# Two attention layers on eight cores: the first layer's last pair and the small products in plain float32

## The chip, the cores and the metric

The kernel runs on the eight NeuronCores of one Trainium2 chip, one image of the batch on each; the cores don't talk to each other. The time is device microseconds of the slowest core. Engines: PE (TensorE, matrix products; PEld is its weight load), ACT (ScalarE), DVE (VectorE), POOL (GpSimd) and SP (SyncE, which issues the DMAs). Each engine works through its own instructions strictly in order; semaphores tie them together.

## What is computed

Two layers for an image x of 128 channels by 1024 positions. The second gets the first's z as its x.

```python
# layer 0, N = 1024, C = 128
theta, phi, g = conv1x1(x, ...)
scores = einsum('bcn,bcm->bnm', theta, phi)
attn = softmax(scores, axis=-1)
y = einsum('bnm,bcm->bnc', attn, g)
y = y.reshape(B, C, H, W)                 # reinterpreted, not transposed
z = (1.0 - w) * x + w * conv1x1(y, wz_w, wz_b)
# layer 1, q and k have 16 rows
q, k, v = Wq z + bq, Wk z + bk, Wv z + bv
att = softmax(q^T k / sqrt(16), axis=-1)
out = gamma * einsum('bcj,bij->bci', v, att)
result = Wf concat([out, z]) + bf
```

## The kernel before

The 1024 rows of each attention matrix are cut into 8 tiles of 128 (`k`, `j`), two tiles make a pair of 256 (`p`, `b`, four pairs; `LAST` is pair 3). Each engine has an order written out by hand as a string (`PE_ORDER`, `ACT_ORDER`, `DVE_ORDER`, `POOL_ORDER`), and `run` calls a small function for each word of it. An instruction waits on semaphores inside that function, and what stands behind it in the string waits too.

Most products are made with the fp32r type. To keep float32's precision each operand is split in two parts, `hi` (rounded) and `lo` (what is left), and `three` issues hi x hi, hi x lo and lo x hi. The `hi` part is made by ACT, the `lo` part by DVE (for some weights both by POOL). A few products and the transposes use plain float32.

**First layer.** For tile k: `s0 k h` makes the scores of half h in one of two score buffers; DVE takes the maximum (`max0`) and a bias, ACT the exponential with the sum of its row (`exp0`). `turn k bank` transposes four 128x128 blocks of the probabilities into a bank of PSUM (L406). `hi k bank` (ACT, L588) and `lo k bank` (DVE, L733) split them into `pt_hi` and `pt_lo`. `pv0 p c` multiplies them with `g_hi`, `g_lo` (L416 to L418, 256 columns), six products in each of four chunks c. The result is turned the wrong way round, so ACT takes it (`take`), PE turns it back (`yT`, L435), ACT scales it by the inverse sums (`yh`) and DVE makes the low part (`yl`). `z p` is the product with the weights wz, DVE adds the residual share (`zd`), ACT and DVE split it (`zh`, `zl`). From z come `qk p` (queries and keys in one product; ACT's `low`, then DVE's `k` and `q`) and `v p` (`vh`, `vl`). For pair 3, qk is made from y directly with the merged weights wqz, on top of a residual part (`qkr`).

**Second layer.** `s1 j h` makes scores, again in two buffers; `s1 j 0` waits for the exponential of tile j-2 (`exp1`). DVE's `max1 j` and ACT's `exp1 j` follow. For the first quarter (tiles 8 and 9 in `turn`, pair b = 0) the probabilities are turned, split and multiplied with v (`pv1 0 c`), and divided by their sums at the end (`f 0`, `fc`, `om`, `oa`). For the other three pairs only the maximum and the sum are kept: `log b` and POOL's `shift b` make a row that `rows b` and ACT's `row b` put into the queries, then `ls b c` makes the scores again, already transposed and shifted, ACT's `le b c` takes the exponential, `lh` and `ll` split it, and `pv1 b c` multiplies it with v. `f b` adds the share of z, `out b` takes the result, SP stores it.

`stay n w` issues n products of no use, 256 columns each, into the accumulator; it waits for the semaphore that says that the accumulator is free (w=1: for the values of v, as v 3 is made there).

## Time and profile before

| what | us |
|---|---|
| time, median of 2 runs (lowest, highest) | 85.44 (84.32, 86.56) |
| the profiled execution, time | 83.85 |
| its span on the slowest core (the cores: 79.2 to 81.4) | 81.4 |
| PE busy | 75.5 |
| DVE busy | 62.6 |
| ACT busy | 56.3 |
| POOL busy | 18.6 |

All rows below are of the slowest core, core 3. A time at the head of a row is in microseconds from the start of its span; the whole program takes 2.45 us more than the span. Busy PE time is not PE at its peak, as the ends of its instructions are modelled: the distance from one start to the next tells more.

### The profile page before, as it was taken

How to read it: one execution, taken by the hardware profiler on the slowest of the kernel's cores; microseconds unless marked ns; L12 is line 12 of the kernel's file. 1: busy time of each engine (PE TensorE's matmuls, PEld its weight loads, DVE VectorE, ACT ScalarE, POOL GpSimd, SP SyncE). 2: the span in 40 equal slices, each digit the busy share in tenths (PEclk: the TensorE clock that was granted, in tenths of full speed). 3: DMA queues.
4: the chain of work that ended last, by engine and by line, in shares of the span. 5: the costliest groups of instructions: out<-in, count | busy, mean ns of one | idle time of the engine just before them, and what ended most of it. 6: DMA issues, size and time to landing. Idle time of an engine off the chain costs nothing.

```text
span 81.4 us, 1602 instructions; the slowest of 8 cores (79.2 to 81.4 us)
## 1 busy us (share of the span) xinstructions
PE 75.5 (93%) x524; PEld 69.9 (86%) x524; DVE 62.6 (77%) x137; ACT 56.3 (69%) x118; POOL 18.6 (23%) x43
## 2 busy tenths in 40 slices
...
DMA packets 1590, 2.27 MB, mean 28 GB/s; under 512 B 176, under 2 KB 1200, under 8 KB 1584
## 3 DMA queue, kind: packets, MB, share of 16 engines
...
HBM read 1.66 MB, written 0.52 MB: 27 GB/s over the span
## 4 chain that ended last, share of the span: by engine, by line
PE 56%; issue 26%; DVE 5%; DMA 4%; POOL 4%; ACT 1%; SPq 0%; DVEq 0%; POOLq 0%
PE trans L406 5%; PE scores L304 5%; PE scores L306 5%; PE scores L305 5%; DMA x_raw<-x_tiles_dram 4%; PE trans L517 4%; PE misc L543 2%; PE misc L545 2%; PE misc L544 2%; PE accum L543 2%; PE accum L545 2%; PE accum L544 2%; PE accum L418 2%; PE accum L416 2%; PE accum L417 2%
## 5 line engine op out<-in xcount | busy, mean ns | idle before, releaser
L733 DVE TENSOR_TENSOR pt_lo<-trans,pt_hi 128x512 fp32r<-128x512 f32 x20 | 13.5, 684 | 1.8 <-ACT pt_hi L588 1.7
L588 ACT ACTIVATE pt_hi<-trans 128x512 fp32r<-128x512 f32 x20 | 11.5, 598 | 3.9 <-PE trans L406 3.6
L718 DVE TENSOR_REDUCE neg_max<-scores 128x1 f32<-128x1024 f32 x8 | 9.8, 1224 | 2.3 <-PE scores L306 2.1
L406 PE MATMUL trans<-ident,probs 128*128 128x128 f32 x80 | 11.1, 273 | 0.0
L406 PEld LDWEIGHTS trans<-ident,probs 128*128 128x128 f32 x80 | 9.2, 140 | 1.2 <-issue 0.3
L774 DVE TENSOR_REDUCE neg_max<-scores 128x1 f32<-128x1024 f32 x8 | 9.6, 1216 | 0.6 <-PE scores L491 0.6
L416 PE MATMUL accum<-pt_hi,g_hi 128*128 128x256 f32 x32 | 9.7, 303 | 0.0
L580 ACT ACTIVATE probs<-scores,exp_bias 128x1024 f32<-128x1024 f32 x8 | 9.0, 1121 | 0.8 <-DVE exp_bias L724 0.7
L418 PE MATMUL accum<-pt_hi,g_lo 128*128 128x256 f32 x32 | 9.0, 283 | 0.0
L417 PE MATMUL accum<-pt_lo,g_hi 128*128 128x256 f32 x32 | 9.0, 282 | 0.0
L786 DVE TENSOR_TENSOR pt_lo<-late_full,pt_hi 128x512 fp32r<-128x512 f32 x12 | 8.0, 686 | 0.2
L641 ACT ACTIVATE late_full<-trans 128x512 f32<-128x512 f32 x12 | 7.1, 600 | 0.1
L898 POOL TENSOR_TENSOR shift<-neg_max,log_sum 128x2 f32<-128x2 f32 x3 | 0.7, 245 | 27.6 <-ACT log_sum L629 27.6
L304 PE MATMUL scores<-x_hi,theta_hi 128*128 128x512 f32 x16 | 7.0, 438 | 0.0
L491 PE MATMUL scores<-k_op,q_op 128*128 128x512 f32 x16 | 6.1, 430 | 0.9 <-ACT probs L624 0.9
L306 PE MATMUL scores<-x_hi,theta_lo 128*128 128x512 f32 x16 | 6.8, 423 | 0.0
L305 PE MATMUL scores<-x_lo,theta_hi 128*128 128x512 f32 x16 | 6.7, 421 | 0.0
L624 ACT ACTIVATE scores<-scores,neg_max 128x1024 f32<-128x1024 f32 x6 | 6.6, 1100 | 0.0
L417 PEld LDWEIGHTS accum<-pt_lo,g_hi 128*128 128x128 f32 x32 | 6.1, 191 | 0.0
L416 PEld LDWEIGHTS accum<-pt_hi,g_hi 128*128 128x128 f32 x32 | 6.1, 191 | 0.0
L418 PEld LDWEIGHTS accum<-pt_hi,g_lo 128*128 128x128 f32 x32 | 6.1, 190 | 0.0
L312 PE MATMUL scores<-warm_ones 128*128 128x256 f32 x17 | 5.1, 442 | 1.0 <-DVE warm_ones L668 1.0
...
## 6 DMA issues: line engine op xcount, KB each, us to landing
...
```

Of the source, the lines that this page charges most:

```text
L304: nc.tensor.matmul(dst, hi_l, hi_r, start=start, stop=False)
L305: nc.tensor.matmul(dst, hi_l, lo_r, start=False, stop=False)
L306: return nc.tensor.matmul(dst, lo_l, hi_r, start=False, stop=stop)
L406: last = nc.tensor.transpose(trans[:, bank, tile(n)], probs[:, k % 2, tile(4 * bank + n)], ident[:, :])
L416: nc.tensor.matmul(result0, g_hi[:, tile(n)], pt_hi[:, p % 2, n, :], start=(n == 0), stop=False)
L417: nc.tensor.matmul(result0, g_hi[:, tile(n)], pt_lo[:, p % 2, n, :], start=False, stop=False)
L418: last = nc.tensor.matmul(result0, g_lo[:, tile(n)], pt_hi[:, p % 2, n, :], start=False, stop=(n == KT - 1))
L580: nc.scalar.activation(probs[:, k % 2, :], scores[:, k % 2, :], ACT.Exp, bias=exp_bias[:, k:k + 1], accum_out=row_sum[:, k:k + 1]).then_in ...
L588: nc.scalar.activation(pt_hi[:, p % 2, 4 * bank:4 * bank + 4, tile(i)], trans[:, bank, :].rearrange("p (n q) -> p n q", n=4), ACT.Copy).th ...
L718: nc.vector.tensor_reduce(neg_max[:, k:k + 1], scores[:, k % 2, :], AX.X, ALU.max, negate=True).then_inc(max_ready, 1)
L733: nc.vector.tensor_tensor(pt_lo[at], trans[:, bank, :].rearrange("p (n q) -> p n q", n=4), f(pt_hi[at]), ALU.subtract).then_inc(pt_lo_read ...
L774: nc.vector.tensor_reduce(neg_max[:, KT + j:KT + j + 1], scores[:, j % 2, :], AX.X, ALU.max, negate=True).then_inc(max_ready, 1)
```

## The change

- The last pair of the first layer is multiplied the other way round: the turned probabilities are the weights and g is what streams (`pvy i c`, `pv_last`), for each of its two tiles i in two halves c, in plain float32, 16 products of 128 columns. The result needs no turning: `yT 3`, `take 3`, `yh 3` and `yl 3` go, ACT scales it straight out of PSUM (`yl i` in ACT's order, `last_y`).
- The probabilities of that pair (tiles 6 and 7) and of the second layer's turned quarter (tiles 8 and 9) are no longer split: one copy for each bank (`cp k`), bank 0 by ACT, bank 1 by DVE. `pv1 0` becomes eight plain float32 products.
- z, q/k, v, and the share of z in the result (`f`) become one plain float32 product each (v: two) instead of `three`; their splits by ACT, DVE and POOL go, those of the weights too. `last_qk` is cut in two (`qkl i`).
- ACT copies g and v in full (`g_full`, `v_full`); GpSimd splits both (`g_parts`, `v_parts`), since pv0 0 to 2 and pv1 1 to 3 still use `three` terms.
- The orders of all engines are new from there on; `stay` stands in other places with other counts (4, 4, 5, 1, 1), and in its first place waits for the first tile's y. `zd 3` stands behind `max1 0`. `cp 9` stands before `max1 4` where `lo 9 1` stood behind `max1 5`.

```diff
@@ -50,10 +51,10 @@
     "theta 2, g 2, theta 3, s0 2 0, s0 2 1, turn 0 0, turn 0 1, g 3, s0 3 0, s0 3 1, turn 1 0, turn 1 1, s0 4 0, s0 "
     "4 1, turn 2 0, pv0 0 0, pv0 0 1, pv0 0 2, turn 2 1, pv0 0 3, turn 3 0, s0 5 0, s0 5 1, yT 0, turn 3 1, pv0 1 0, "
     "s0 6 0, s0 6 1, turn 4 0, turn 4 1, z 0, pv0 1 1, s0 7 0, s0 7 1, turn 5 0, turn 5 1, pv0 1 2, pv0 1 3, setup, "
-    "turn 6 0, turn 6 1, pv0 2 0, yT 1, pv0 2 1, qk 0, turn 7 0, pv0 2 2, pv0 2 3, turn 7 1, z 1, yT 2, pv0 3 0, pv0 "
-    "3 1, pv0 3 2, z 2, pv0 3 3, qk 1, v 0, yT 3, qkr, qk 2, v 1, s1 0 0, stay 1 0, qk 3, z 3, stay 10 0, s1 0 1, v "
-    "2, s1 1 0, s1 1 1, v 3, s1 2 0, s1 2 1, turn 8 0, turn 8 1, s1 3 0, s1 3 1, stay 7 1, turn 9 0, stay 1 1, s1 4 "
-    "0, f 0, s1 4 1, turn 9 1, stay 1 1, s1 5 0, s1 5 1, pv1 0 0, rows 1, pv1 0 1, s1 6 0, s1 6 1, ls 1 0, ls 1 1, "
+    "turn 6 0, turn 6 1, pv0 2 0, yT 1, pv0 2 1, qk 0, turn 7 0, pv0 2 2, pv0 2 3, turn 7 1, z 1, yT 2, pvy 0 0, pvy "
+    "0 1, qk 1, pvy 1 0, z 2, pvy 1 1, v 0, qkr, qk 2, v 1, qkl 0, s1 0 0, qkl 1, z 3, v 2, stay 4 0, s1 0 1, s1 1 "
+    "0, s1 1 1, v 3, stay 4 1, s1 2 0, s1 2 1, turn 8 0, turn 8 1, s1 3 0, s1 3 1, stay 5 1, turn 9 0, stay 1 1, s1 "
+    "4 0, f 0, s1 4 1, turn 9 1, stay 1 1, s1 5 0, s1 5 1, pv1 0 0, rows 1, pv1 0 1, s1 6 0, s1 6 1, ls 1 0, ls 1 1, "
     "pv1 0 2, f 1, s1 7 0, pv1 0 3, ls 1 2, s1 7 1, ls 1 3, rows 2, pv1 1 0, ls 2 0, f 2, pv1 1 1, ls 2 1, pv1 1 2, "
     "pv1 1 3, ls 2 2, ls 2 3, rows 3, pv1 2 0, ls 3 0, f 3, ls 3 1, pv1 2 1, ls 3 2, pv1 2 2, ls 3 3, pv1 2 3, pv1 3 "
     "0, pv1 3 1, pv1 3 2, pv1 3 3"
...
@@ -61,24 +62,22 @@
 ACT_ORDER = (
     "x 0, ahi, x 1, thh 0, x 2, thh 1, gh 0, gh 1, exp0 0, thh 2, gh 2, thh 3, exp0 1, hi 0 0, hi 0 1, gh 3, exp0 2, "
     "hi 1 0, hi 1 1, hi 2 0, exp0 3, hi 2 1, hi 3 0, take 0, exp0 4, hi 3 1, yh 0, exp0 5, hi 4 0, hi 4 1, exp0 6, "
-    "hi 5 0, zh 0, hi 5 1, exp0 7, take 1, hi 6 0, yh 1, hi 6 1, low 0, hi 7 0, take 2, hi 7 1, yh 2, zh 1, zh 2, "
-    "take 3, low 1, yh 3, vh 0, low 2, vh 1, low 3, zh 3, vh 2, exp1 0, vh 3, exp1 1, hi 8 0, hi 8 1, exp1 2, hi 9 "
-    "0, exp1 3, fc 0, log 1, hi 9 1, exp1 4, row 1, exp1 5, le 1 0, le 1 1, log 2, exp1 6, le 1 2, lh 1 2, row 2, le "
-    "1 3, lh 1 3, le 2 0, exp1 7, log 3, le 2 1, out 1, le 2 2, row 3, le 2 3, le 3 0, le 3 1, lh 3 1, le 3 2, lh 3 "
-    "2, le 3 3, lh 3 3, out 2, out 3"
+    "hi 5 0, hi 5 1, exp0 7, take 1, cp 6, yh 1, low 0, cp 7, take 2, yh 2, low 1, yl 0, low 2, yl 1, low 3, vh 0, "
+    "vh 1, vh 2, exp1 0, vh 3, exp1 1, cp 8, exp1 2, cp 9, exp1 3, fc 0, log 1, exp1 4, row 1, exp1 5, le 1 0, le 1 "
+    "1, log 2, exp1 6, le 1 2, lh 1 2, row 2, le 1 3, lh 1 3, le 2 0, exp1 7, log 3, le 2 1, out 1, le 2 2, row 3, "
+    "le 2 3, le 3 0, le 3 1, lh 3 1, le 3 2, lh 3 2, le 3 3, lh 3 3, out 2, out 3"
 )
 DVE_ORDER = (
-    "xl 0, alo, hb 0, xl 1, thl 0, xl 2, thl 1, wg, wu, hb 1, gs, wzf, max0 0, u 0, gl 0, bias 0, u 1, gl 1, max0 1, "
-    "thl 2, u 2, bias 1, thl 3, gl 2, max0 2, lo 0 0, bias 2, lo 0 1, u 3, inv 0, max0 3, lo 1 0, gl 3, lo 1 1, wqk, "
-    "bias 3, max0 4, lo 2 0, bias 4, lo 2 1, lo 3 0, max0 5, inv 1, bias 5, lo 3 1, yl 0, max0 6, lo 4 0, bias 6, zd "
-    "0, inv 2, lo 4 1, max0 7, bias 7, lo 5 0, lo 5 1, zl 0, setupd, lo 6 0, inv 3, yl 1, lo 6 1, lo 7 0, k 0, q 0, "
-    "zd 1, lo 7 1, yl 2, zl 1, zd 2, zl 2, k 1, q 1, yl 3, vl 0, k 2, q 2, zd 3, k 3, q 3, zl 3, max1 0, max1 1, vl "
-    "1, vl 2, vl 3, max1 2, lo 8 0, inv 4, max1 3, lo 8 1, lo 9 0, max1 4, max1 5, lo 9 1, max1 6, lh 1 0, lh 1 1, "
-    "ll 1 0, om 0, ll 1 1, max1 7, ll 1 2, ll 1 3, lh 2 0, ll 2 0, lh 2 1, oa 0, ll 2 1, lh 2 2, lh 2 3, ll 2 2, lh "
-    "3 0, ll 2 3, ll 3 0, ll 3 1, ll 3 2, ll 3 3"
+    "xl 0, alo, hb 0, xl 1, thl 0, xl 2, thl 1, wg, wu, hb 1, gs, wzf, max0 0, u 0, bias 0, u 1, max0 1, thl 2, u 2, "
+    "bias 1, thl 3, max0 2, lo 0 0, bias 2, lo 0 1, u 3, inv 0, max0 3, lo 1 0, lo 1 1, wqk, bias 3, max0 4, lo 2 0, "
+    "bias 4, lo 2 1, lo 3 0, max0 5, inv 1, bias 5, lo 3 1, max0 6, lo 4 0, bias 6, zd 0, inv 2, lo 4 1, max0 7, "
+    "bias 7, lo 5 0, lo 5 1, setupd, cp 6, inv 3, k 0, q 0, cp 7, zd 1, k 1, q 1, zd 2, k 2, q 2, k 3, q 3, max1 0, "
+    "zd 3, max1 1, max1 2, cp 8, inv 4, max1 3, cp 9, max1 4, max1 5, max1 6, lh 1 0, lh 1 1, ll 1 0, om 0, ll 1 1, "
+    "max1 7, ll 1 2, ll 1 3, lh 2 0, ll 2 0, lh 2 1, oa 0, ll 2 1, lh 2 2, lh 2 3, ll 2 2, lh 3 0, ll 2 3, ll 3 0, "
+    "ll 3 1, ll 3 2, ll 3 3"
 )
 POOL_ORDER = (
-    "gb, res 0, res 1, res 2, res 3, resl, wqk, late, shift 1, shift 2, shift 3"
+    "gb, g 0, g 1, g 2, g 3, res 0, res 1, res 2, res 3, v 0, v 1, v 2, v 3, shift 1, shift 2, shift 3"
 )
 
 
...
-                    pe.wait_ge(v_ready, PAIRS)
+                    pe.wait_ge(v_copied, PAIRS)
                 else:
-                    pe.wait_ge(accum_drained, PAIRS)
+                    pe.wait_ge(y_ready, 2 * LAST + 1)
                 for _ in range(count):
                     nc.tensor.matmul(result0, warm_ones[:, :], warm_ones[:, :].unsqueeze(1).broadcast_to([P, 2, P]),
...
+            def pv_last(i, c):
+
+                if c == 0 and i == 0:
+                    pe.wait_ge(accum_drained, LAST)
+                elif c == 0:
+                    take_bank(("y", LAST))
+                pe.wait_ge(*copied(FIRST_WHOLE + i, c))
+                for n in range(4 * c, 4 * c + 4):
+                    last = nc.tensor.matmul(y_bank(i), pt_whole[:, LAST % 2, n, tile(i)], g_full[:, tile(n)], start=(n == 0), stop=(n == KT - 1))
+                last.then_inc(pv_done, 1)
...
             def z(p):
                 dst = take_bank(("z", p))
-                pe.wait_ge(wz_ready, 3)
+                pe.wait_ge(wz_ready, 1)
                 pe.wait_ge(y_ready, 2 * p + 2)
-                three(dst, wz[:, 0, :], wz[:, 1, :], y_hi[:, pair(p)], y_lo[:, pair(p)]).then_inc(z_made, 1)
+                nc.tensor.matmul(dst, wz_full[:, :], y_full[:, pair(p)], start=True, stop=True).then_inc(z_made, 1)
 
             def last_qk_residual():
 
                 dst = take_bank(("qk", LAST))
-                pe.wait_ge(wqk_ready, 9)
-                pe.wait_ge(last_residual_ready, 2)
-                three(dst, wqk[:, 0, :], wqk[:, 1, :], last_residual[:, 0, :], last_residual[:, 1, :], stop=False)
-
-            def last_qk():
-
-                pe.wait_ge(wqz_ready, 2)
-                pe.wait_ge(y_ready, 2 * PAIRS)
-                three(group_bank(("qk", LAST)), wqz[:, 0, :], wqz[:, 1, :], y_hi[:, pair(LAST)], y_lo[:, pair(LAST)],
-                      start=False).then_inc(qk_made, 1)
+                pe.wait_ge(wqk_ready, 7)
+                pe.wait_ge(residual_ready, PAIRS)
+                nc.tensor.matmul(dst, wqk, residual[:, pair(LAST)], start=True, stop=False)
+
+            def last_qk(i):
+
+                t = 2 * LAST + i
+                pe.wait_ge(setup_drained, 3)
+                pe.wait_ge(y_ready, t + 1)
+                last = nc.tensor.matmul(group_bank(("qk", LAST))[:, tile(i)], wqz_full[:, :], y_full[:, tile(t)], start=False,
+                                        stop=(i == 1))
+                if i == 1:
+                    last.then_inc(qk_made, 1)
 
             def qk(p):
-                if p == LAST:
-                    last_qk()
-                    return
                 dst = take_bank(("qk", p))
-                pe.wait_ge(wqk_ready, 9)
-                pe.wait_ge(z_lo_ready, p + 1)
-                three(dst, wqk[:, 0, :], wqk[:, 1, :], z_hi[:, pair(p)], z_lo[:, pair(p)]).then_inc(qk_made, 1)
+                pe.wait_ge(wqk_ready, 7)
+                pe.wait_ge(z_drained, p + 1)
+                nc.tensor.matmul(dst, wqk, z_full[:, pair(p)], start=True, stop=True).then_inc(qk_made, 1)
 
             def v(p):
                 dst = v_bank(p)
                 if p < 2:
-                    pe.wait_ge(pt_lo_ready, 2 * (KT - 1) + p + 1)
+                    pe.wait_ge(*copied(KT - 1, p))
                 elif p < LAST:
-                    pe.wait_ge(v_ready, p - 1)
+                    pe.wait_ge(v_copied, p - 1)
                 else:
-                    pe.wait_ge(accum_drained, PAIRS)
-                pe.wait_ge(wv_ready, 2)
-                pe.wait_ge(z_lo_ready, p + 1)
+                    pe.wait_ge(y_ready, 2 * LAST + 1)
+                pe.wait_ge(setup_drained, 3)
+                pe.wait_ge(z_drained, p + 1)
                 for i in range(2):
-                    t = 2 * p + i
-                    last = three(dst[:, tile(i)], z_hi[:, tile(t)], z_lo[:, tile(t)], wv[:, 0, :], wv[:, 1, :])
+                    last = nc.tensor.matmul(dst[:, tile(i)], z_full[:, tile(2 * p + i)], wv_full[:, :], start=True, stop=True)
                 last.then_inc(v_made, 1)
...
-                    pe.wait_ge(pt_lo_ready, 2 * (KT + 2 * TURNED - 1) + n + 1)
+                    pe.wait_ge(*copied(KT + 2 * TURNED - 1, n))
...
             def f_part(b):
-                pe.wait_ge(wf2_ready, 2)
-                pe.wait_ge(z_lo_ready, b + 1)
+                pe.wait_ge(rest_loaded, 16)
+                pe.wait_ge(z_drained, b + 1)
                 if b < TURNED:
 
                     pe.wait_ge(*drained(users(None)[-1]))
@@ -527,27 +554,31 @@
                     for i in range(2):
                         at = KT + 2 * b + i
                         nc.tensor.transpose(misc[:, tile(i)], r_inv[:, at:at + 1].broadcast_to([P, P]), ident[:, :])
-                    three(misc[:, PAIR:HALF], wf2[:, 0, :], wf2[:, 1, :], z_hi[:, pair(b)], z_lo[:, pair(b)]).then_inc(f_made, 1)
+                    nc.tensor.matmul(misc[:, PAIR:HALF], wf2, z_full[:, pair(b)], start=True, stop=True).then_inc(f_made, 1)
                 else:
                     pe.wait_ge(row_ready, b - TURNED + 1)
-                    three(result1(b), wf2[:, 0, :], wf2[:, 1, :], z_hi[:, pair(b)], z_lo[:, pair(b)], stop=False)
+                    nc.tensor.matmul(result1(b), wf2, z_full[:, pair(b)], start=True, stop=False)
 
             def pv1(b, c):
-                pe.wait_ge(v_ready, PAIRS)
                 if b < TURNED:
-                    pe.wait_ge(pt_lo_ready, 2 * (KT + 2 * b + 1) + c // 2 + 1)
-                else:
-                    pe.wait_ge(*hi_of(b, c))
-                    pe.wait_ge(late_lo_ready, chunk(b, c) + 1)
+                    pe.wait_ge(v_copied, PAIRS)
+                    pe.wait_ge(*copied(KT + 2 * b + 1, c // 2))
+                    for n in range(2 * c, 2 * c + 2):
+                        last = nc.tensor.matmul(result1(b), v_full[:, tile(n)], pt_whole[:, b % 2, n, :], start=(n == 0), stop=(n == KT - 1))
+                    last.then_inc(pv_done, 1)
+                    return
+                pe.wait_ge(v_lo_ready, PAIRS)
+                pe.wait_ge(*hi_of(b, c))
+                pe.wait_ge(late_lo_ready, chunk(b, c) + 1)
                 for n in range(2 * c, 2 * c + 2):
-                    nc.tensor.matmul(result1(b), v_hi[:, tile(n)], pt_hi[:, b % 2, n, :], start=(b < TURNED and n == 0), stop=False)
+                    nc.tensor.matmul(result1(b), v_hi[:, tile(n)], pt_hi[:, b % 2, n, :], start=False, stop=False)
                     nc.tensor.matmul(result1(b), v_hi[:, tile(n)], pt_lo[:, b % 2, n, :], start=False, stop=False)
                     last = nc.tensor.matmul(result1(b), v_lo[:, tile(n)], pt_hi[:, b % 2, n, :], start=False, stop=(n == KT - 1))
                 last.then_inc(pv_done, 1)
...
+            def whole_copy(k):
+
+                act.wait_ge(trans_ready, 2 * k + 1)
+                nc.scalar.activation(whole(k, 0), trans[:, 0, :].rearrange("p (n q) -> p n q", n=4), ACT.Copy).then_inc(pt_act_copied, 1)
+
+            def last_y(i):
+
+                t = 2 * LAST + i
+                act.wait_ge(pv_done, CHUNKS * LAST + 2 * (i + 1))
+                act.wait_ge(r_inv_ready, PAIRS)
+                made = nc.scalar.activation(y_full[:, tile(t)], y_bank(i), ACT.Copy, scale=r_inv[:, t:t + 1])
+                made.then_inc(y_ready, 1)
+
...
-                act.wait_ge(pv_done, CHUNKS * (PAIRS + b - 1))
+                act.wait_ge(pv_done, CHUNKS * (PAIRS + b - 1 if b == LAST else LAST))
...
+            def whole_copy(k):
+
+                dve.wait_ge(trans_ready, 2 * k + 2)
+                nc.vector.tensor_copy(whole(k, 1), trans[:, 1, :].rearrange("p (n q) -> p n q", n=4)).then_inc(pt_dve_copied, 1)
...
+            def g_parts(p):
+
+                pool.wait_ge(g_copied, p + 1)
+                nc.gpsimd.tensor_copy(g_hi[:, pair(p)], g_full[:, pair(p)]).then_inc(g_hi_ready, 1)
+                pool.wait_ge(g_hi_ready, p + 1)
+                nc.gpsimd.tensor_tensor(g_lo[:, pair(p)], g_full[:, pair(p)], f(g_hi[:, pair(p)]), ALU.subtract).then_inc(g_lo_ready, 1)
+
+            def v_parts(p):
+
+                pool.wait_ge(v_copied, p + 1)
+                nc.gpsimd.tensor_copy(v_hi[:, pair(p)], v_full[:, pair(p)]).then_inc(v_hi_ready, 1)
+                pool.wait_ge(v_hi_ready, p + 1)
+                nc.gpsimd.tensor_tensor(v_lo[:, pair(p)], v_full[:, pair(p)], f(v_hi[:, pair(p)]), ALU.subtract).then_inc(v_lo_ready, 1)
 
```

## Rows read from the trace of the kernel before

**Rows 1.** Stretches: busy us (count) of PE, PEld, DVE, ACT, POOL; clock; DMA.
```profile
17.50:30.00 12.50, 12.50 (x92) 11.48 (x90) 11.19 (x28) 9.55 (x21) 6.19 (x10) 1.00 0.01 2
...
52.00:60.00 8.00, 7.06 (x49) 5.99 (x48) 7.92 (x12) 7.27 (x15) 0.00 (x0) 1.00 0.00 0
...
66.00:76.00 10.00, 9.84 (x78) 9.30 (x78) 9.02 (x18) 9.57 (x21) 0.78 (x3) 1.00 0.08 28
```

**Rows 2.** Chain that ended last (start us, us, what): PE spacing.
```profile
17.50 0.87 PE trans L406 x8
...
24.58 0.12 PE accum L416
```

**Rows 3.** Timeline: from the last pair to the second layer's scores.
```profile
48.34 0.58 ACT L610 ACTIVATE qk_low<-misc,rest 128x256 fp32r<-128x256 f32 x1
...
48.88 0.39 ACT L615 ACTIVATE v_hi<-trans 128x256 fp32r<-128x256 f32 x1
...
49.64 0.57 ACT L610 ACTIVATE qk_low<-scores,rest 128x256 fp32r<-128x256 f32 x1 [0.37 <-PE scores L306]
...
50.55 0.49 DVE L759 SCALAR_TENSOR_TENSOR k_op<-scores,rest,qk_low 64x256 fp32r<-64x256 f32 x1
...
51.14 0.47 PE L491 MATMUL scores<-k_op,q_op 128*128 128x512 f32 x1
```

**Rows 4.** Timeline: the second layer's maxima, exponentials and scores.
```profile
51.80 2.34 DVE L774 TENSOR_REDUCE neg_max<-scores 128x1 f32<-128x1024 f32 x2
...
54.16 0.38 ACT L615 ACTIVATE v_hi<-accum 128x256 fp32r<-128x256 f32 x1
...
54.31 0.73 PE L491 MATMUL scores<-k_op,q_op 128*128 128x512 f32 x2 [0.94 <-ACT probs L624]
...
55.08 1.22 DVE L774 TENSOR_REDUCE neg_max<-scores 128x1 f32<-128x1024 f32 x1
...
58.19 1.28 DVE L733 TENSOR_TENSOR pt_lo<-trans,pt_hi 128x512 fp32r<-128x512 f32 x2
...
59.38 2.35 DVE L774 TENSOR_REDUCE neg_max<-scores 128x1 f32<-128x1024 f32 x2
...
60.67 1.12 ACT L624 ACTIVATE scores<-scores,neg_max 128x1024 f32<-128x1024 f32 x1
```

**Rows 5.** Timeline: from exp1 5 to the last result.
```profile
62.33 1.09 ACT L624 ACTIVATE scores<-scores,neg_max 128x1024 f32<-128x1024 f32 x1
...
71.26 0.41 PE L502 MATMUL misc<-ident_r,shift_cols 128*128 128x128 f32 x2
...
78.75 0.48 ACT L660 ACTIVATE o_sb<-misc,f_bias 128x256 f32<-128x256 f32 x1 [1.98 <-PE misc L545]
```

**Rows 6.** Timeline of PE's weight loads (start us, us): two plain float32 products.
```profile
36.37 0.31 PEld L425 LDWEIGHTS scores<-rest 128*128 128x128 f32 x2
...
36.60 0.30 PEld L426 LDWEIGHTS scores<-rest 128*128 128x128 f32 x2
```

**Rows 7.** Timeline: z of pair 1 and qk of pair 1, weight loads.
```profile
42.23 0.19 PEld L304 LDWEIGHTS scores<-y_hi,wz 128*128 128x128 f32 x1
...
46.02 0.19 PEld L304 LDWEIGHTS scores<-z_hi,wqk 128*128 128x128 f32 x1
```

**Rows 8.** Costliest groups of the page: what the copies replace.
```profile
L733 DVE TENSOR_TENSOR pt_lo<-trans,pt_hi 128x512 fp32r<-128x512 f32 x20 | 13.5, 684 | 1.8 <-ACT pt_hi L588 1.7
L588 ACT ACTIVATE pt_hi<-trans 128x512 fp32r<-128x512 f32 x20 | 11.5, 598 | 3.9 <-PE trans L406 3.6
```

**Rows 9.** Groups of DVE by form: a copy that reads SBUF.
```profile
L780 DVE CAST pt_hi<-late_full 128x512 fp32r<-128x512 f32 x7 | 3.0, 424 | 0.9 <-ACT late_full L641 0.8
```

**Rows 10.** Groups of POOL by form: its subtraction of 128x256.
```profile
L853 POOL TENSOR_TENSOR last_residual<-residual,last_residual 128x256 fp32r<-128x256 f32 x1 | 0.7, 742 | 0.1
```

**Rows 11.** Timeline: last g taken by ACT, first product with it on PE.
```profile
19.03 0.39 ACT L574 ACTIVATE g_hi<-misc 128x256 fp32r<-128x256 f32 x1
...
22.89 0.36 PE L416 MATMUL accum<-pt_hi,g_hi 128*128 128x256 f32 x1
```

More of the change, by code:

```diff
@@ L263, in chunk, with copied, whole @@
             return CHUNKS * (b - TURNED) + c
+        def copied(k, bank):
+            return (pt_act_copied, pt_dve_copied)[bank], k - FIRST_WHOLE + 1
+        def whole(k, bank):
+            p, i = divmod(k, 2)
+            return pt_whole[:, p % 2, 4 * bank:4 * bank + 4, tile(i)]
         def hi_of(b, c):
@@ L614, in v @@
                 act.wait_ge(v_made, p + 1)
-                nc.scalar.activation(v_hi[:, pair(p)], v_bank(p), ACT.Copy).then_inc(v_hi_ready, 1)
+                nc.scalar.activation(v_full[:, pair(p)], v_bank(p), ACT.Copy).then_inc(v_copied, 1)
             def exp1(j):
```

110 lines of the change are left out of this document (41 added, 69 removed).

## The prediction

> **What bounds the kernel now.** I read the table by stretches first, for the busy share and the granted clock [rows 1], then the spacing of PE's instructions in the chain that ended last [rows 2], then the timeline of the two places where the chain passes to other engines [rows 3, 4], then the end [rows 5].
>
> Up to 50 us PE is the bound. PE, DVE and ACT are all over three quarters busy there, but only PE has no hole, and its clock is at the full 2.4 GHz (1.00). The spacing proves it better than the busy share: an f32r product with 256 columns comes every 0.12 us, a transpose every 0.87/8 = 0.11 us. In 17.50 to 30.00 PE is busy 12.50 of 12.50 us, and the instructions issued there at these spacings fill the stretch. So work taken from ACT or DVE before 42 us gives nothing. Only PE's own work moves that part.
>
> From about 46.2 to 51.1 us a chain sets the time: the last pair's sum ends, ACT takes it, PE turns it, ACT and DVE scale and split it, q and k of pair 3 are made (ACT 49.64, DVE 50.55), and the second half of the second layer's first scores starts at 51.14 [rows 3]. PE fills its time there with ten `stay` products. I call 51.14 T; the next part is told relative to it.
>
> From T on a ring turns: scores of tile j+2 may start when exp of tile j is done (two buffers), then DVE's maximum (1.2 us), then ACT's exp (1.1 us). In 52 to 60 us DVE is busy 7.92 of 8.00 us, ACT 7.27 [rows 1]. The points to hold on to [rows 4]: `s1 2` at T+3.17, max of tile 2 at T+3.94, max of tiles 4 and 5 from T+8.24, exp of tile 4 at T+9.53. From exp of tile 5 (T+11.19) ACT and then PE are nearly full (9.57 and 9.84 of 10 us [rows 1]) until the last result at 78.75 [rows 5]. A delay of exp 5 therefore comes out at the end; nothing there can take it back.
>
> **The price of a plain float32 product.** It is issued as two records. With 128 columns the pair takes 36.60 - 36.37 = 0.23 us [rows 6]. With 256 columns no row shows it. Below, it is 0.23 again, if the two weight loads (0.115 us each) are all that counts. Above, it is twice 0.23 = 0.46, if columns count. I take 0.46: a row of 128 columns is the nearest, and twice the columns are twice that work. Both ends are kept. The Trainium skill, FP8 and Floating Point Precision, section TensorE Precision Notes, says that true FP32 takes four passes through the array; by it 256 columns would take 4 x 256 / 2.4 GHz = 0.43 us, an estimate, against 0.36 us for the three f32r products replaced, so the rule speaks against this change and for the upper end.
>
> **Part by part, PE up to the last sum.** z and qk of a pair: 0.46, or 0.23, in place of three products at 0.12. z 0 and qk 0 lie before 42.23: 2 x 0.10, of which I take +0.15, since the old z 0 also shows a load behind a transpose; at the low end -0.35. v of a pair: two products of 128 columns, 0.46, in place of six f32r ones. From z 1 to the end of the last pair's sum it took 46.02 - 42.23 = 3.79 us [rows 7]. Now this stretch holds z 1, the turn of y 2 (0.22), 16 float32 products with 128 columns (3.68; before, 24 at 0.12 = 2.9), qk 1 (which moved forward) and z 2: 0.46 x 3 + 0.22 + 3.68 = 5.28. The sum thus ends at E = 42.23 + 0.15 + 5.28 = 47.66, where the old one ended at about 46.2. With 0.23 for 256 columns E = 46.5.
>
> **From E to T.** What is removed is real: the take, the turn, the two splits of y. But a wait replaces them. ACT's order is now low 2, yl 1, low 3, vh 0, and low 2 needs qk 2, which PE issues after v 0, the residual part and qk 2: E + 0.46 + 0.46 + 0.46 = E+1.38, +0.17 to drain, so low 2 starts at E+1.55. The next step follows a low after 48.88 - 48.34 = 0.54; yl 1 takes about 0.37; `qkl 1` starts at E+2.5. Its end 0.4 later starts low 3, and after 0.54 vh 0 (0.38). PE's queue is in order: v 2 waits for vh 0 (it reuses its bank), and behind v 2 stand `stay 4 0` (4 x 0.12) and s1 0 1. So E+2.5 +0.4 +0.54 +0.4 = E+3.84 for v 2, +0.46 +0.48 = E+4.8 for the scores. k 3, which they also need, is done by E+4.0; the stays cost the rest. T = 52.5, or +1.35 us. With 0.23: E+4.4 = 50.95, or -0.2.
>
> **The ring.** DVE loses four pt_lo of 0.684 for tiles 8 and 9 and the last three v_lo (half the elements, some 0.4); two copies come in [rows 8]. A copy of 128x512 from PSUM lies between 0.42 (the copy from SBUF [rows 9]) and 0.68 (two inputs); I take 0.55. ACT loses two copies of 0.598 [rows 8]. That is 2.8 us off DVE and 1.1 off ACT. Yet two waits are put in.
> First, `stay 4 1` stands before `s1 2` and waits for vh 3, which ACT starts only after exp 0: 54.16 = T+3.02 [rows 4], done T+3.40, four stays to T+3.93. So s1 2 starts 0.76 late, and with it max 2 (T+4.7), exp 2 (T+5.95). Some of it comes back, as ACT has room now: cp 8 on DVE to T+6.5, max 3 to T+7.75, exp 3 T+7.8 to T+8.9.
> Second, DVE's order is max 3, cp 9, max 4. cp 9 needs `turn 9 1`, which PE issues behind s1 4 1. s1 4 0 waits for exp 2 (T+7.2), f 0 takes 0.22 + 0.46, s1 4 1 (512 columns) 0.24, turn 9 1 0.44 to T+8.8, drain 0.2, cp 9 to T+9.55. Before, `lo 9 1` stood after max 5 and max 4 began at T+8.24 right behind 58.19 + 1.28. Now max 4 begins at T+9.6 and exp 4, 1.29 later as before, at T+10.85: +1.3 us. Row 1 and exp 5 hang on exp 4 and log 1 and come 1.66 behind it as before. With 0.23 in f 0: +1.1. The copy's bounds move this by -0.2 to +0.25.
>
> **The end.** From exp 5 on nothing is taken from ACT. pv1 0 (eight products with 256 columns, 3.7 against 2.9) and f 1, f 2 grow by 0.6 on PE up to `rows 3` at 71.26, which waits for ACT's log 3 rather than for PE; the small holes of PE before it cover them. f 3 behind it adds 0.1. With 0.23: -0.1.
>
> **What costs nothing.** g is split on GpSimd. Its subtraction takes 0.742 us at this size [rows 10], and a copy no more: under 1.6 us for a pair. The last g is taken at 19.42 and first needed at 22.89 [rows 11], so it fits; late by more than 1.9 us it would stop PE. The split v is first needed by pv1 1, behind exp 5; vh 3 is done by T+3.4, six or more us ahead. The removed splits of weights on GpSimd were off the path.
>
> **Sum.** +1.35 (T) +1.3 (ring) +0.1 (end) = +2.75 us on the profiled execution, 83.85 + 2.75 = 86.6. (It lies under the median of the two runs, 85.44, and near the lower, 84.32; I go by it.) The low bounds together, -0.2 +1.1 -0.1 = +0.8, give 84.7; the copy at 0.68 gives 86.9.
>
> **Rivals.** (1) Float32 with 256 columns is bound by its loads, 84.7: the unresolved price speaks for it, that 128 columns already take what the loads do; chance 0.13. (2) The two waits don't bite, because the order on each engine leaves more room than I read (exp 0 or turn 9 earlier), while float32 costs 0.46: T +1.35, ring -1.0 (ACT's share of 7.27 less 1.1 in a stage that it fills), end +0.1: 84.3; chance 0.13. (3) Faster: what is taken from DVE decides. It is 99% busy in 52 to 60 us, and if the ring follows it and ACT, -1.0, and 256 columns cost 0.23, -0.3, then 82.6. It decides only if max 4 begins before T+8.2. Against it: cp 9 stands ahead of max 4 in a strict order and needs a transpose behind s1 4 1. Chance 0.10. (4) PE's waits at T and in the ring let its clock fall to 1.2 GHz; the hole of 0.94 us before 54.31 left it at 1.00 [rows 1, 4], so this is unlikely: some 2 us more, 88.5; chance 0.05. The forecast has the rest, 0.59.
>
> **Numbers.** 86.6 us; its own range 85.8 to 87.4. The range reaches down over rivals 1 and 2 to 84.0 and up to 87.6; left out are rival 3, rival 4 and a tail. A measurement of this kernel tells about 2% (1.7 us) from no change: slower 0.62 (the forecast, nearly all, and rival 4), same 0.28 (rivals 1 and 2), faster 0.10.
>
> **What would show it.** The spacing of z's two records (0.23 each, or 0.115); the start of s1 0 1 near 52.5; low 2 ahead of yl 1 with ACT idle before it; s1 2 behind four stays; a DVE hole before cp 9, with max 4 some 9.6 us behind s1 0 1; exp 5 at T+12.5. If max 4 begins by T+8.6 (T its own s1 0 1), or s1 0 1 by 51.2, the prediction is wrong there.

## The result

| | kernel before | changed kernel |
|---|---|---|
| time, median us (lowest to highest, runs) | 84.82 (83.12 to 86.59, 10) | 88.90 (88.12 to 90.48, 11) |
| ratio, 95% interval | | 1.0565 [1.0478, 1.0652] |
| profiled execution, us; its slowest core, us | 83.85; 81.4 | 89.14; 87.2 |
| PE, DVE, ACT, POOL busy on that core, us | 75.5, 62.6, 56.3, 18.6 | 79.2, 54.8, 53.1, 22.7 |

Slower, and by 4.1 us where 2.75 was forecast. The ratio compares the undisturbed (fast) executions of both kernels alone and so isn't that of the medians (1.048); by it the difference is some 4.7 us, 88.6 against 83.8. DVE lost 7.8 us of work and ACT 3.2, and none of it came out. The view of the cores comes first, as eight cores run the same program here:

```profile
core 0: 83.4 us, clock 1.000
...
core 3: 86.0 us, clock 0.960
core 4: 82.9 us, clock 0.979
...
core 6: 87.2 us, clock 1.000
core 7: 83.2 us, clock 1.000
```

They differ by 4.3 us, and neither the slowest (clock 1.000) nor the fastest (0.979) is explained by its mean clock. That mean can mislead. On core 6, where it says 1.00, two products of 512 columns still start 0.43 us apart at 16 us, and 0.23 us apart only behind 17.5; 0.43 us is their distance on core 5 too between 9 and 12 us, where the granted clock reads 0.50, and core 4 is at 0.23 at 13 us already (stretches of cores 5 and 6, then the timeline of PE on cores 5, 6, 6 and 4, two rows each):

```profile
9.00:12.00 3.00, 3.00 (x11) 2.47 (x9) 2.07 (x9) 0.00 (x0) 0.97 (x4) 0.50 0.04 15
13.00:17.50 4.50, 4.50 (x17) 3.92 (x17) 1.26 (x5) 1.86 (x4) 2.26 (x4) 1.00 0.00 0
...
9.91 0.63 PE L316 MATMUL scores<-x_hi,theta_hi 128*128 128x512 f32 x1
10.33 0.63 PE L317 MATMUL scores<-x_lo,theta_hi 128*128 128x512 f32 x1
...
15.90 0.63 PE L316 MATMUL scores<-x_hi,theta_hi 128*128 128x512 f32 x1
16.33 0.63 PE L317 MATMUL scores<-x_lo,theta_hi 128*128 128x512 f32 x1
...
18.93 0.40 PE L317 MATMUL scores<-x_lo,theta_hi 128*128 128x512 f32 x1
19.17 0.40 PE L318 MATMUL scores<-x_hi,theta_lo 128*128 128x512 f32 x1
...
13.34 0.39 PE L317 MATMUL scores<-x_lo,theta_hi 128*128 128x512 f32 x1
13.57 0.39 PE L318 MATMUL scores<-x_hi,theta_lo 128*128 128x512 f32 x1
```

So core 6 ran at half its clock up to 17.5 us. Its third exp starts at 22.27 us, that of core 4 at 16.67 (x's second part was split 1.4 us later on it as well), and this late start, not the rest of its program, makes it the slowest. I cut each core's span at six events: the third exp of the first layer, its last exp, then in the second layer the first maximum, exp of tile 4, exp of tile 5 and the last result. On the kernel before all eight cores then agree within 0.05 us in each stretch from the third exp on (0.07 in the sum); only the part ahead of it differs (17.4 to 19.5 us).

| us | before | changed | changed, clock fallen |
|---|---|---|---|
| third exp to last exp, layer 1 | 16.57 | 16.53 | 16.53 |
| last exp to first maximum, layer 2 (the way to T) | 15.71 | 16.87 | 16.87 |
| first maximum to exp 4 (the ring) | 8.85 | 10.33 | 11.60 |
| exp 4 to exp 5 | 1.66 | 1.63 | 1.63 |
| exp 5 to last result | 16.41 | 16.55 | 16.57 |
| sum | 59.20 | 61.91 | 63.20 |
| cores of the profile | 8 | 6 | 2 (cores 4 and 5) |

The rows of the changed kernel below are of core 0, whose clock did not fall in the ring. Its third exp starts at 18.47 (19.52 on the core shown of before), its last exp of layer 1 at 35.00 (36.09); a time of core 0 plus 1.09 is thus on the scale of the prediction up to T.

Timeline, products in plain float32 (answers to [rows 6]) and the path to the second layer's scores (to [rows 3]):

```profile
45.21 0.60 PE L470 MATMUL misc<-y_full,wz_full 128*128 128x256 f32 x2
...
45.65 1.05 PE L446 MATMUL scores<-g_full,pt_whole 128*128 128x128 f32 x8
...
46.54 0.61 PE L506 MATMUL trans<-wv_full,z_full 128*128 128x128 f32 x4
...
48.05 0.57 ACT L650 ACTIVATE qk_low<-misc,rest 128x256 fp32r<-128x256 f32 x1 [2.71 <-PE misc L493]
...
48.52 0.36 ACT L632 ACTIVATE y_full<-scores,r_inv 128x128 f32<-128x128 f32 x1
...
49.52 0.56 ACT L650 ACTIVATE qk_low<-scores,rest 128x256 fp32r<-128x256 f32 x1 [0.64 <-PE scores L484]
...
50.41 0.71 PE L506 MATMUL trans<-wv_full,z_full 128*128 128x128 f32 x4
...
50.88 0.72 PE L334 MATMUL accum<-warm_ones 128*128 128x256 f32 x4
...
51.44 0.85 PE L518 MATMUL scores<-k_op,q_op 128*128 128x512 f32 x3
```

z of a pair (x2: two records) is followed after 45.65 - 45.21 = 0.44 us. The sum of the last pair ends where v starts, at 46.54, which is 47.63 on the prediction's scale (47.66 forecast). `low 2` stands ahead of `yl 1`, with ACT idle for 2.71 us before it. s1 0 1 starts at 51.44, or 52.53 (T = 52.5 forecast).

Timeline, the ring (answers to [rows 4]):

```profile
51.87 1.23 DVE L799 TENSOR_REDUCE neg_max<-scores 128x1 f32<-128x1024 f32 x1 [0.75 <-PE scores L518]
...
53.01 0.41 DVE L783 TENSOR_TENSOR z_full<-misc,residual 128x256 f32<-128x256 f32 x1
...
53.57 0.68 PE L506 MATMUL accum<-wv_full,z_full 128*128 128x128 f32 x4 [1.28 <-DVE z_full L783]
...
54.72 0.74 PE L334 MATMUL accum<-warm_ones 128*128 128x256 f32 x4 [0.47 <-ACT v_full L655]
...
55.30 0.62 PE L518 MATMUL scores<-k_op,q_op 128*128 128x512 f32 x2
...
60.34 0.69 DVE L774 COPY pt_whole<-trans 128x512 f32<-128x512 f32 x1 [1.37 <-PE trans L422]
...
60.95 2.35 DVE L799 TENSOR_REDUCE neg_max<-scores 128x1 f32<-128x1024 f32 x2
...
62.20 1.09 ACT L664 ACTIVATE scores<-scores,neg_max 128x1024 f32<-128x1024 f32 x1 [1.25 <-DVE neg_max L799]
...
63.83 1.09 ACT L664 ACTIVATE scores<-scores,neg_max 128x1024 f32<-128x1024 f32 x1
```

Both waits are there. `s1 2` starts behind four `stay` products at T+3.86 (3.93 forecast). DVE waits 1.37 us ahead of `cp 9`, and max 4 follows at T+9.51 (9.6), exp 4 at T+10.76 (10.85), exp 5 at T+12.39 (12.5). The last result starts at 80.38, 16.55 us behind exp 5 (16.42 in [rows 5]).

One thing was not forecast: PE's two waits, 1.28 and 0.47 us, with only the 0.68 us of `v 3` between. The first is there because `zd 3` stands behind `max1 0` in DVE's order. On core 4 the same rows lie 1.8 us earlier, and the table by stretches shows what follows (busy us and count of PE, PEld, DVE, ACT, POOL; the clock is the third number from the end):

```profile
46.00:50.00 4.00, 3.66 (x22) 2.72 (x22) 1.93 (x4) 2.32 (x6) 1.30 (x3) 1.00 0.00 0
50.00:53.00 3.00, 1.25 (x8) 0.66 (x6) 2.69 (x3) 1.68 (x4) 2.04 (x5) 0.99 0.02 5
53.00:54.00 1.00, 1.00 (x5) 1.00 (x6) 0.00 (x0) 0.99 (x2) 0.92 (x2) 0.50 0.00 0
54.00:56.50 2.50, 2.50 (x12) 2.20 (x12) 1.23 (x1) 0.62 (x2) 0.14 (x1) 0.53 0.00 0
56.50:60.00 3.50, 3.50 (x25) 3.00 (x25) 2.09 (x4) 2.96 (x7) 0.00 (x0) 1.00 0.00 0
```

PE, busy 1.25 of 3 us from 50 to 53, gets 0.50 of its clock (1.2 GHz) for some 3 us, though it is full of work by then, and this core's ring takes 11.59 us instead of 10.33.

### The profile page after: what moved, and what is told of

Read it like the earlier page. It is cut to its first block, busy times and chain, and to the rows that moved or that the text cites. A ratio compares the mean times of both kernels' runs of the same rounds, so it can differ in the third digit from the quotient of the medians.

```text
span 87.2 us, 1521 instructions; the slowest of 8 cores (82.9 to 87.2 us)
## 1 busy us (share of the span) xinstructions
PE 79.2 (91%) x498; PEld 70.7 (81%) x498; DVE 54.8 (63%) x113; ACT 53.1 (61%) x109; POOL 22.7 (26%) x47
## 3 DMA queue, kind: packets, MB, share of 16 engines
HBM read 1.66 MB, written 0.52 MB: 25 GB/s over the span
## 4 chain that ended last, share of the span: by engine, by line
PE 70%; ACT 10%; DVE 8%; DMA 6%; issue 2%; SPq 1%; DVEq 0%; ACTq 0%
PE trans L422 9%; DMA x_raw<-x_tiles_dram 6%; PE scores L316 5%; PE scores L318 5%; PE scores L317 5%; ACT scores L664 4%; DVE neg_max L799 4%; PE accum L434 3%; PE accum L435 3%; PE accum L433 3%; PE trans L544 3%; PE accum L446 2%; PE scores L446 2%; PE misc L576 2%; PE misc L575 2%
## 5 line engine op out<-in xcount | busy, mean ns | idle before, releaser
L619 ACT ACTIVATE pt_hi<-trans 128x512 fp32r<-128x512 f32 x12 | 6.7, 596 | 3.4 <-PE trans L422 3.2
L768 DVE TENSOR_TENSOR pt_lo<-trans,pt_hi 128x512 fp32r<-128x512 f32 x12 | 8.0, 683 | 0.8 <-ACT pt_hi L619 0.8
L907 POOL CAST v_hi<-v_full 128x256 fp32r<-128x256 f32 x4 | 1.6, 397 | 24.6 <-ACT v_full L655 24.6
L316 PE MATMUL scores<-x_hi,theta_hi 128*128 128x512 f32 x16 | 7.6, 473 | 0.0
L433 PE MATMUL accum<-pt_hi,g_hi 128*128 128x256 f32 x24 | 7.5, 313 | 0.0
L435 PE MATMUL accum<-pt_hi,g_lo 128*128 128x256 f32 x24 | 6.8, 283 | 0.0
L434 PE MATMUL accum<-pt_lo,g_hi 128*128 128x256 f32 x24 | 6.8, 282 | 0.0
L544 PE MATMUL trans<-q_op,k_op 128*128 128x256 f32 x24 | 5.1, 301 | 0.1
L324 PEld LDWEIGHTS scores<-warm_ones 128*128 128x128 f32 x17 | 4.2, 329 | 1.0 <-DVE warm_ones L708 1.0
L716 DVE TENSOR_TENSOR x_lo<-x_raw,x_hi 128x256 fp32r<-128x256 f32 (+1 forms) x3 | 1.5, 515 | 5.2 <-ACT x_hi L591 5.2
```

What stands on the lines that cost most here:

```text
L316: nc.tensor.matmul(dst, hi_l, hi_r, start=start, stop=False)
L324: nc.tensor.matmul(scores[:, 0, 0:PAIR], warm_ones[:, :], warm_ones[:, :].unsqueeze(1).broadcast_to([P, 2, P]), start=True, stop=True)
L433: nc.tensor.matmul(result0, g_hi[:, tile(n)], pt_hi[:, p % 2, n, :], start=(n == 0), stop=False)
L434: nc.tensor.matmul(result0, g_hi[:, tile(n)], pt_lo[:, p % 2, n, :], start=False, stop=False)
L435: last = nc.tensor.matmul(result0, g_lo[:, tile(n)], pt_hi[:, p % 2, n, :], start=False, stop=(n == KT - 1))
```

## The experiments

Two theories for what the sum of +2.7 leaves over. **A**: PE's waits in the ring let its clock fall on some of the eight cores, and the slowest core sets the time. **B**: the rest lies ahead of the third exp, in the arrival of x and the early clock. "Sum" below is from the third exp to the last result on a core whose clock did not fall; each ratio is to the kernel before on the same chip (its medians beside the three sets of runs: 85.73, 84.18 and 85.27 us).

**The changed kernel again.**

> The changed kernel, unaltered. Theory A (three losses add: the chain up to the second layer's first maximum about +1.2 us, the ring of maxima and exponentials +1.5 us through two waits, and on top a PE clock that falls in the holes of the ring on some cores, so that the slowest of eight pays about 1.3 us more): undisturbed cores repeat 10.3 us from the maximum of tile 0 to exp of tile 4 (before: 8.9), some 2 of 8 cores show a granted clock under 1 between 50 and 62 us, ratio to before about 1.05. Theory B (the loss above 2.7 us lies in the first 16 us, in when the inputs land and when PE's clock rises, and is chance): the ratio of this repetition comes down to about 1.03, and clock falls lie before 16 us in both kernels alike.

88.84 us, ratio 1.0347 [1.0230, 1.0463]. Sum 61.90; in its profile the clock fell in the ring on six of eight cores (63.2), against two in the first one. The size of the loss thus depends on the execution; the stages don't. The slowest core of this profile, 6, is one of the six; in the first one it wasn't, as core 6 kept its clock in the ring.

**Products into PE's hole.**

```
-    s1 1 1, v 3,
+    s1 1 1, stay 9 0, v 3,
```

> The changed kernel with nine idle products (stay 9 0, 9 x 0.12 = 1.1 us) put before v 3, where PE waits 1.28 us for z of pair 3. Nothing else moves. Theory A: no clock fall between 50 and 62 us on any core, the stage times of undisturbed cores as in the control within 0.1 us, and the median time about 1 us under the control. Theory B: the same time as the control. A third theory (the waits themselves cost all, clock or not): same time and the clock falls stay.

87.73 us, 1.0222 [1.0076, 1.0368]. No stage moved (sum 61.9), no core's clock fell, and the median is 1.1 us below the control's. Nine products that compute nothing kept the clock up on all eight cores, as A says. That they made the kernel 1.1 us faster rests on two medians of six executions each, and the intervals of their ratios overlap. The waits are now these (timeline of PE, core 5):

```profile
50.65 1.24 PE L334 MATMUL accum<-warm_ones 128*128 128x256 f32 x9
52.10 0.68 PE L506 MATMUL accum<-wv_full,z_full 128*128 128x128 f32 x4 [0.21 <-DVE z_full L783]
53.25 0.74 PE L334 MATMUL accum<-warm_ones 128*128 128x256 f32 x4 [0.47 <-ACT v_full L655]
```

**cp 9 behind the maxima.**

```
-    max1 3, cp 9, max1 4, max1 5,
+    max1 3, max1 4, max1 5, cp 9,
```

> The changed kernel with DVE's copy cp 9 behind max1 5, where the low part stood before. Theory A: max of tile 4 starts 1.1 us earlier relative to max of tile 0 (8.0 in place of 9.1), exp of tile 4 at +9.1 in place of +10.3, and 1.0 us comes out at the end. Rival (row 1, log 1 and the first product of the quarter hold exp of tile 5 anyway): exp of tile 5 moves by less than 0.3 us and the end with it.

88.03 us, 1.0325 [1.0176, 1.0473]. First maximum to exp 4 took 9.30 (-1.03, as expected), but exp 5 to the end 17.07 (+0.52). PE explains that: in its order the scores of tile 6 stand behind `pv1 0 0` and `pv1 0 1`, and those start 9.40 us behind s1 0 1 (49.81 and 51.44) in both kernels, so that the maximum of tile 6 now comes 0.92 us behind exp 5 where it was 0.40 (timeline of PE, core 5 here, then core 0 of the changed kernel):

```profile
59.21 1.03 PE L567 MATMUL accum<-pt_whole,v_full 128*128 128x256 f32 x4
...
60.84 1.03 PE L567 MATMUL accum<-pt_whole,v_full 128*128 128x256 f32 x4
```

Sum 61.4, half of what was expected. Seven of eight cores fell in the ring, as PE's waits are untouched.

**Without stay 4 1.**

```
-    v 3, stay 4 1, s1 2 0,
+    v 3, s1 2 0,
```

> The changed kernel without the four idle products between v 3 and s1 2 0. Theory A: s1 2 starts 0.9 us earlier relative to max of tile 0 (2.5 in place of 3.4), max of tile 4 and exp of tile 5 about 0.85 us earlier, the end too. Rival (the idle products keep PE's clock up, so that taking them away costs clock): more cores with a clock under 1 between 50 and 62 us, and no gain in the median.

88.38 us (four runs, 86.22 to 88.75). The ring took 9.52 (-0.81), the sum is 61.1, and no core fell in the ring, though v 3's wait of 1.28 us stays, with one of 0.13 behind it. The rival, that the idle products keep the clock up, thus falls, as far as this profile goes. The median doesn't show the gain; on the mean core it does, 83.6 us against 85.4 of the control.

**The kernel before again.**

> The kernel before, unaltered. Open is what makes the changed kernel 3.4 to 4.1 us slower on the mean core when the stages from the third exp of the first layer on explain 2.7. Theory A (clock falls in the second layer's ring): here that stretch is 59.2 us on all eight cores and no core falls to 0.50 behind 40 us; time ratio 1.00. Theory B (the rest lies ahead of that exp and is chance): the third exp starts at 16.7 to 22.3 us as in the changed kernel, on a mean near 19.5. Theory C (the change itself delays the first 18 us): the mean start is near 18.4 again.

Sum 59.20, no fall, third exp at 18.48 us on the mean core.

**One wait of the change in the kernel before.**

```
-    v 3, s1 2 0,
+    v 3, stay 4 1, s1 2 0,
```

> The kernel before with one wait of the change put in: stay 4 1 in front of s1 2, waiting for vh 3. Theory A: the price of the wait is what taking it out of the changed kernel gave back, 0.8 us: from the third exp to the last result 60.0 us (before 59.2), ratio near 1.01, the clock stays at 1.00 in the ring since v 3 does not wait here. Rival (the wait is only costly together with the float32 work, being hidden by the buffers otherwise): 59.2 us, ratio 1.00.

86.48 us, 1.0391 [1.0256, 1.0526]. Two misses, both instructive. The price is 1.25 us and not 0.8 (sum 60.45), since here the wait is for v's low part, which DVE makes behind two maxima. And the clock did fall, on six of eight cores (sum 61.96). Timeline of PE on core 3, and its stretches:

```profile
52.43 0.74 PE L322 MATMUL accum<-warm_ones 128*128 128x256 f32 x4 [1.84 <-DVE v_lo L770]
53.01 0.62 PE L491 MATMUL scores<-k_op,q_op 128*128 128x512 f32 x2
```

```profile
50.00:52.00 2.00, 0.60 (x6) 0.45 (x5) 2.00 (x5) 1.71 (x4) 0.00 (x0) 1.00 0.00 0
52.00:54.00 2.00, 1.57 (x11) 1.44 (x12) 0.71 (x3) 0.86 (x2) 0.00 (x0) 0.99 0.00 0
54.00:56.00 2.00, 2.00 (x9) 1.80 (x8) 1.82 (x4) 1.64 (x3) 0.00 (x0) 0.50 0.00 0
56.00:58.00 2.00, 2.00 (x13) 1.93 (x13) 1.64 (x2) 0.81 (x3) 0.00 (x0) 0.66 0.00 0
```

With none of the change's float32 products, one entry in PE's order cost the kernel before 2.3 us of its median on that chip, where the whole change costs 3.1 to 4.1.

**zd 3 ahead of the first maximum.**

```
-    q 3, max1 0, zd 3, max1 1,
+    q 3, zd 3, max1 0, max1 1,
```

> The changed kernel with DVE making zd 3 ahead of max1 0, not behind it. Theory A: v 3 no longer waits 1.3 us, PE's hole of that length goes, no core's clock falls in the ring, the median is about 87.6 (the slowest core loses the 1.3 us), and the stage sum from the third exp stays within 0.3 of 61.9. Theory B (early part only): the falls stay on half of the cores or more and the median is 88.8.

89.87 us, 1.0799 [1.0666, 1.0932]; sum 61.85, but six of eight cores fell. The median is 1 us above the control's, but the mean core is not slower (85.2 us, 85.4 there); so it is the spread of the cores that differs, and why is open. I had been wrong on where the hole goes: v 3 runs at once, and the whole wait moves to the stays behind it, because v_full 3 is taken by ACT only after exp 0 (timeline of PE, core 0):

```profile
52.97 0.74 PE L334 MATMUL accum<-warm_ones 128*128 128x256 f32 x4 [1.92 <-ACT v_full L655]
```

**Scores ahead of v 2.**

```
-    z 3, v 2, stay 4 0, s1 0 1,
+    z 3, s1 0 1, v 2,
```

> The changed kernel with s1 0 1 ahead of v 2 and without stay 4 0: the part of the way to the second layer's first maximum that the order costs. Theory A: 0.46 of v 2 and 0.48 of the stays go, less what k 3's own lateness holds back: from the last exp of the first layer to the first maximum 16.2 to 16.4 us in place of 16.87 (15.71 before). Rival (the float32 products alone set it, and low 3, k 3 end just as v 2 does): 16.8.

One run, 86.78 us. The way to the first maximum took 16.22 (-0.65), the sum is 61.26, no core fell. PE's waits are 0.80 and 0.47 us here.

**All moves together** (also yl 1 ahead of low 2, and stay 4 0 kept).

```
-    yl 0, low 2, yl 1, low 3 ... z 3, v 2, stay 4 0, s1 0 1 ... v 3, stay 4 1, s1 2 0
-    q 3, max1 0, zd 3 ... max1 3, cp 9, max1 4, max1 5
+    yl 0, yl 1, low 2, low 3 ... z 3, stay 4 0, s1 0 1, v 2 ... v 3, s1 2 0
+    q 3, zd 3, max1 0 ... max1 3, max1 4, max1 5, cp 9
```

> The changed kernel with five moves in its orders: yl 1 ahead of low 2, s1 0 1 ahead of v 2, zd 3 ahead of max1 0, stay 4 1 gone, cp 9 behind max1 5. My sum: 61.9 - 0.9 (the way to s1 0 1) - 0.8 (stay) - 0.5 (cp 9 with what it gives back) = 59.7 from the third exp to the last result, against 59.2 before, and no clock fall in the ring: ratio 1.00 to 1.015. Rival (float32's own extra time on PE, 16 products, comes through whatever the order): 60.5 to 61, ratio 1.02. If the moves beat the kernel before, the sum is under 59.2.

85.13 us, 1.0203 [1.0090, 1.0317]. Sum 59.86 (59.7 expected), no core fell: 16.14 to the first maximum, 8.47 to exp 4 (0.38 less than before, the one stage that gained more than 0.05; the work taken from DVE and ACT is the likely reason), 17.08 from exp 5 to the end. So the order was worth 61.91 - 59.86 = 2.05 us, and 0.66 is left over the kernel before.

**The loads' addresses**, against what is left of B. In all seven profiles of changed kernels taken by then x's second part was split later than in the three of the kernel before, though the transfers are the same; their places in SBUF were not. `old_address` gives the changed kernel those of before, `low_address` the kernel before those of the changed one (a part of the first edit; g_full moves behind residual too, and in the second the split weights do):

```
+        room = sb("room", [P, 10, P])
         f_bias = sb("f_bias", [P, 1])
```

> The changed kernel with 5 KB of unused room ahead of x_raw (where the dropped split weights stood) and g_full behind residual, so that x and the image are loaded to the same places in SBUF as in the kernel before. Open is why the second part of x arrives later in all seven profiles of changed kernels (splitting of it starts at 5.8 to 6.2 us on the mean core, against 5.0 to 5.7 in the three of the kernel before). Theory C1 (where the loads land matters): 5.4, the third exp 0.7 us earlier (18.7), and the median falls from 88.8 to about 88.1. Theory B (the arrival is no matter of the addresses): 6.1 and 19.3, median 88.8.

> The kernel before with the five split weights moved behind residual, so that x_raw lies 5 KB lower and residual where the changed kernel has it; nothing else differs. Theory C1: the splitting of x's second part starts at 6.1 us in place of 5.4, the third exp at 19.1 in place of 18.5, ratio 1.008. Theory B: 5.4 and 18.5, ratio 1.00.

88.82 us, 1.0448 [1.0371, 1.0525] (x's second part at 5.7 us, third exp at 19.06, sum 61.9, two cores fallen), and 85.12 us, 0.9988 [0.9932, 1.0044] (6.2, 19.09, sum 59.2). The profile of low_address by itself would speak for the addresses, which asked for 6.1 and 19.1, and that of old_address lies half way; but these are single executions, and the arrival varies that much without a change (5.0 and 5.7 in the two profiles of the kernel before). The times speak against them: a ratio of 1.008 was expected of low_address and lies outside its interval, and 88.82 is not 88.1.

**One more move**, s1 6 ahead of pv1 0 1, on top of all moves and the old addresses.

```
-    pv1 0 0, rows 1, pv1 0 1, s1 6 0, s1 6 1,
+    pv1 0 0, rows 1, s1 6 0, s1 6 1, pv1 0 1,
```

> The changed kernel with the five moves, the loads at the old addresses, and s1 6 ahead of pv1 0 1, so that DVE's hole of 0.85 us before max1 6 closes. My sum: 59.85 - 0.3 = 59.5 from the third exp to the last result (59.2 before), no clock fall in the ring, ratio 1.00 to 1.015. Rival (the hole only moves: pv1 0 and with it the first output come later and exp 6 gains nothing at the end): 59.9, ratio 1.02.

86.11 us, 1.0130 [1.0055, 1.0204]; sum 60.2, exp 5 to the end 17.42 (+0.34). The rival was right. DVE's hole before max1 6 shrank from 0.85 to 0.31 us, but pv1 0 1 starts 0.84 us later beside exp 5, the first output 0.33 later, and the end with it. (That the ratio is lower than that of all moves, 1.0203, is within their intervals; the sum is the finer measure.) No version here beats the kernel before.

**PE's waits and the clock, over all profiles.** PE's waits are those behind the start of s1 0 1, up to s1 2.

| PE's waits there, us | kernels | cores whose clock fell in the ring |
|---|---|---|
| 0.94 | before, before_again, low_address | 0 of 24 |
| 0.21 + 0.47 | fill_hole | 0 of 8 |
| 1.20 | all_fixes, fixes_2 | 0 of 16 |
| 0.80 + 0.47 | scores_first | 0 of 8 |
| 1.28 + 0.13 | no_stay41 | 0 of 8 |
| 1.28 + 0.47 | changed, control, cp9_late, old_address | 17 of 32 |
| 1.83 | b_stay41 | 6 of 8 |
| 1.92 | zd3_first | 6 of 8 |

The clock fell on none of 64 cores in the kernels that wait up to 1.41 us there, and on 29 of 48 in those that wait 1.75 or more. The sum is a way to sort these kernels and not shown to be the rule: all_fixes and fixes_2 wait 0.57 us more just ahead of s1 0 1, 1.77 in all, and none of their 16 cores fell. What decides in the last three rows which cores fall is open. The Trainium skill, TensorE: Matmul & The Clock Gate, section A second HAM failure mode: psum-queue depth-cycling, tells of a kernel in which PE stood idle for short times often enough for its clock to swing between its two levels. The last three rows of this table agree with it in that short waits are enough (none here is over 1.93 us); each core fell once, though, and didn't swing.

## Why the prediction was wrong

**The sum was right.** From the third exp to the last result it measured 61.91 - 59.20 = +2.71 us, against +2.75. Told by s1 0 1, as the prediction does: T came 1.39 us later (52.53 - 51.14; forecast +1.35), exp 4 stands 1.23 us further from T (10.76 - 9.53; +1.3), the end took 0.14 more (+0.1). The table above has 1.16 and 1.48 for the first two, because the first maximum follows s1 0 1 by 0.43 us where it was 0.66. The time taken from DVE and ACT before 42 us gave 0.04, as said.

**The prices.** Float32 with 256 columns measured 0.44 us (0.46 taken), so rival 1 falls. The Trainium skill, FP8 and Floating Point Precision, section TensorE Precision Notes, gives four passes for float32; the estimate of 0.43 us worked out from them agrees with this trace. The copy measured 0.68 on DVE (0.55 taken); it began 0.1 us before its forecast place, so max 4 was in time all the same. Both waits bite, so rival 2 falls; exp 4 is 1.5 us late rather than 1.0 early, so rival 3 does.

**What failed first: the base.** "It lies under the median of the two runs, 85.44, and near the lower, 84.32; I go by it." The median of ten runs is 84.82, which is 0.97 us over the profiled 83.85. Durations from one execution are fine as a difference, and the difference should have been added to a median. 84.82 + 2.75 = 87.6, the upper end of the range. This holds for the medians. By the ratio the kernel before stands at 83.8, where the profiled execution does, and then not the base but the difference was short, by 2.0 us; the unaltered changed kernel gave 1.0565, 1.0347 and (old_address) 1.0448, so how the miss divides is uncertain by a microsecond. Either way a part beyond the sum is left, and the next step is in it.

**What failed second: rival 4.** "The hole of 0.94 us before 54.31 left it at 1.00 [rows 1, 4], so this is unlikely": a chance of 0.05, kept out of the sum. The hole weighed was that of the kernel before, while the same text had just put another wait on PE. Nothing in it asked how long PE would then stand. `v 3` behind `zd 3` behind `max1 0` was overlooked, and the waits sum to 1.75 us. By itself the overlooked wait costs nothing (without it, in zd3_first, the ring takes 10.27 us in place of 10.33), which is why the sum came out right all the same. A fallen clock costs 1.27 us on its core (a ring of 11.60 against 10.33), not some 2, and not on every core. Of the six profiles in which cores fell, the slowest core was one of them in four; in that of the changed kernel and of old_address it was one that started late. fill_hole prices the fall at 1.1 us of the median, which is an estimate from one pair of medians.

**What is left.** By the medians 88.9 - 87.6 is 1.3 us, and 1.1 of it is put down to the clock in the ring; by the ratio 0.9 of the 2.0 us is left. On the mean core the third exp starts at 19.28 us in ten profiles of changed kernels and at 18.61 in four of the kernel before. Of these 0.67 us, some 0.2 lie between the first and the third exp (medians 5.89 against 5.72 on cores at full clock there), the rest ahead of the first, where x's second part is split at 6.1 and 5.6 us on average. Profiles of either kind overlap there (5.7 to 6.7, and 5.0 to 6.2), so this may be chance. The early clock goes with it: summed over the records of the granted clock, PE was not at full clock for 9.7 us ahead of the third exp on the 80 cores of changed kernels, and for 7.8 us on 30 of the 32 of the other kind (two have no record). Core 6 above had 12.3 us more of that than core 4, and its third exp starts 5.6 us later. The prediction had no term for this part of the kernel. The addresses didn't change the times; the cause stays open.
